# Queries in alternating 64-row blocks, a shared transpose for the last key tiles of two slots, and flat instruction orders

## The diff under test

Own queries are no longer every other block of 128 rows but every other block of 64, and two such blocks make a slot, in the block order 1, 0, 2, 3, 5, 4, 6, 7. In slots 0 and 2 the first 64 rows need the slot's key tile 2s and the last 64 don't; in slots 1 and 3 the last key tile is needed by the last 64 rows only. So GpSimd writes the scaled upper half of tile 2s of slot 0 or 2 into the upper half of the last tile of slot 1 or 3, and one transpose serves both. A pair has 36 blocks to transpose in nine turns, where it had 40 in ten, and the shared ones are multiplied with the values in parts of 64 columns. Two masks are built from row and key positions. GpSimd copies the own columns of the normalised input for the router, which waits for them. There is one buffer of probabilities in place of two, nine buffers of turned blocks in place of six, and the projections of keys and query go to the banks of the scores in place of the ring. The order strings become flat lists with every instruction of every pair written out (name, number, pair), with other places for the expert work; on GpSimd each indirect DMA stands between two scalings. The diff, cut (ACT_ORDER and DVE_ORDER, which are lists of the same kind, are left out):

```diff
+PE_ORDER = """ka.0 kb.0 q.0 lg s3.0 v13 v12 v7 v6 v0 s2.0 v1 v14 v11 s1.0 v9 v10 rk s0.0 ka.1 ov v15 kb.1 v4 v5 v8 v2 t5.0 v3 t0.0 t1.0 t3.0 q.1 t2.0 a0.0 t4.0 t8.0 s3.1 t7.0 t6.0 gt a2.0 a1.0 s2.1 a3.0 a6.0 a5.0 a7.0 s1.1 a4.0 a8.0 s0.1 kb.2 xt0 q.2 ka.2 t5.1 t0.1 t3.1 t1.1 t2.1 t4.1 up0 t8.1 s3.2 a0.1 a4.1 a1.1 a2.1 a5.1 s2.2 t7.1 t6.1 dn0 s0.2 s1.2 o.0 q.3 kb.3 xt1 xt2 ka.3 t2.2 t0.2 up1 t4.2 t5.2 a3.1 a6.1 a7.1 a8.1 t8.2 t3.2 t1.2 s3.3 xt3 up2 dn1 up3 t7.2 s2.3 t6.2 dn2 o.1 s0.3 s1.3 a0.2 a4.2 a3.2 a2.2 a1.2 a6.2 a5.2 a7.2 a8.2 xt4 kb.4 q.4 t5.3 t0.3 t1.3 ka.4 t8.3 t4.3 up4 t3.3 t2.3 s3.4 a0.3 a4.3 t6.3 dn3 s2.4 t7.3 xt5 o.2 dn4 s1.4 s0.4 a5.3 a1.3 a6.3 a2.3 a3.3 a7.3 a8.3 xt6 ka.5 t0.4 t1.4 xt7 q.5 t3.4 t2.4 t5.4 kb.5 t8.4 t4.4 up5 s3.5 up6 up7 dn5 s2.5 t6.4 t7.4 xt8 a0.4 a6.4 a1.4 a2.4 a3.4 a4.4 s0.5 s1.5 xt9 xt10 dn6 up8 ka.6 kb.6 a5.4 a7.4 a8.4 t0.5 o.3 t4.5 t2.5 q.6 xt11 t5.5 dn7 t1.5 dn8 t8.5 up9 t3.5 up10 s3.6 up11 t6.5 dn9 dn10 s2.6 t7.5 dn11 o.4 a0.5 a2.5 s0.6 s1.6 a1.5 a4.5 a3.5 a6.5 a5.5 ka.7 kb.7 t3.6 t0.6 q.7 t4.6 t5.6 a7.5 a8.5 t8.6 t1.6 t2.6 s3.7 a0.6 a3.6 a1.6 s2.7 o.5 a5.6 t6.6 t7.6 s0.7 s1.7 a6.6 a4.6 a2.6 a7.6 a8.6 t0.7 t5.7 t2.7 t3.7 t1.7 o.6 t4.7 a0.7 a1.7 a4.7 a2.7 a3.7 a5.7 t6.7 t7.7 t8.7 a6.7 a7.7 a8.7 tc o.7"""
...
+POOL_ORDER = """rw4 rw5 ow lv4 lv3 lv2 lv5 z31.0 z30.0 z20.0 z21.0 z11.0 z10.0 st0 st1 z0.0 z1.0 st2 wl st3 rs st4 z30.1 z31.1 st5 z21.1 z20.1 st6 st7 z10.1 z11.1 st8 st9 z0.1 z1.1 st10 st11 z30.2 z31.2 z21.2 z20.2 z11.2 z10.2 z1.2 z0.2 z31.3 z30.3 z20.3 z21.3 z10.3 z11.3 gd0 z1.3 z0.3 gd1 gd2 z30.4 z31.4 z20.4 z21.4 gd3 gd4 z10.4 z11.4 gd5 z1.4 gd6 z0.4 z30.5 gd7 z31.5 z21.5 z20.5 gd8 z10.5 z11.5 gd9 z0.5 z1.5 gd10 z31.6 z30.6 z21.6 gb0 z20.6 gb1 gb2 z10.6 z11.6 gb3 gb4 gb5 z1.6 z0.6 gb6 gb7 z30.7 gb8 z31.7 z20.7 z21.7 gb9 z11.7 z10.7 gb10 gb11 z0.7 z1.7"""
...
+        own_high = sb("own_high", [P, OWN], F32R)
+        own_low = sb("own_low", [P, OWN], F32R)
...
-        mask = sb("mask", [P, T], BF16)
+        masks = [sb(f"mask{h}", [P, T], BF16) for h in range(2)]
         other = sb("other", [P, 1])
+        row_at_p = sb("row_at_p", [P, 2])
+        key_at = sb("key_at", [P, 2, 2, HALF])
...
-        probs = [[sb(f"probs{s}{h}", [P, row_at(SLOTS)]) for h in range(2)] for s in range(2)]
-        TURNED = 6
+        probs = [sb(f"probs{h}", [P, row_at(SLOTS)]) for h in range(2)]
+        TURNED = 9
...
-        FAR, NEAR = (2, 3), (0, 1)
-
-        def blocks_of(slots):
-            last = [j for j in range(2 * slots[1] + 2)]
-            both = [j for j in last if j <= 2 * slots[0] + 1]
-            only = [j for j in last if j > 2 * slots[0] + 1]
-            return ([[(h, s, j) for h in range(2) for s in slots] for j in both]
-                    + [[(h, slots[1], j) for h in range(2) for j in only]])
-
-        TURNS = blocks_of(FAR) + blocks_of(NEAR)
-        FAR_TURNS = len(blocks_of(FAR))
+        def both_heads(slots, j):
+            return [(h, s, j) for h in range(2) for s in slots]
+
+        def shared_tile(h, s):
+            return (h, s, None)
+
+        def slots_of(turn):
+            h, s, j = turn
+            return (s, s + 1) if j is None else (s,)
+
+        TURNS = ([both_heads((2, 3), j) for j in (0, 1, 2, 3, 5)]
+                 + [[shared_tile(0, 2), shared_tile(1, 2), *both_heads((3,), 4)],
+                    both_heads((0, 1), 1),
+                    [shared_tile(0, 0), shared_tile(1, 0), *both_heads((1,), 0)],
+                    both_heads((3,), 6) + both_heads((1,), 2)])
         NT = len(TURNS)
...
-        PE_ORDER = """
-            v8 out:-3 v13 v11:-1 v15 dnb:-1 dnc:-1 k0:+1 k1:+1 t9:-2 a4:-2 a6:-2 rk a2:-2 v5:+1 a7:-2 a9:-2 v1:+1
-            a8:-2 sc2 v10 t1:-1 t5:-1 q:+1 t0:-1 t3:-1 tc:-8 v4:+1 ov sc1 sc0 t6:-1 lg:+2 v0 t2:-1 v14 xta a0:-1 a1:-1
-            a5:-1 a3:-1 t8:-1 v6 v3:+1 xtb t7:-1 v7 t4:-1 upa gt xtc sc3:+1 upb dna upc v2:+1 v9:+1 v12:+1"""
-        ACT_ORDER = """
...
+        PROJ_BANKS = {"ka": scores[0][:, 0:BANK], "q": scores[0][:, BANK:2 * BANK], "kb": scores[1][:, 0:BANK]}
+        START = [("x", 0, 0), ("x", 1, 0)]
+        USES = START + [entry for entry in PE_PROGRAM if entry[0] in USED]
         AT = {key: n for n, key in enumerate(USES)}
...
-        def own_columns(t):
-            return t[:, :].rearrange("p (s two c) -> p s two c", two=2, c=P)[:, :, 0, :]
+        def own_columns(t, first=0, end=SLOTS):
+            return t[:, 2 * P * first:2 * P * end].rearrange("p (j two c) -> p j two c", two=2, c=HALF)[:, :, 0, :]
...
             def scale(pair, s, h):
-                at = probs_of(pair, s, h)
-                pool.wait_ge(inverted[s], pair + 1)
-                i = 2 * s + h
-                nc.gpsimd.tensor_scalar(at, at, row_inv[:, pair % 2, i:i + 1], 1.0, ALU.mult, ALU.mult).then_inc(scaled[s], 1)
+                at = probs_of(s, h)
+                pool.wait_ge(inverted, INVERT_AT["i", s, pair])
+                inv = row_inv[:, pair % 2, 2 * s + h:2 * s + h + 1]
+                if s % 2 == 0:
+                    tile, last = slice(2 * s * P, (2 * s + 1) * P), slice((2 * s + 3) * P, (2 * s + 4) * P)
+                    pool.wait_ge(scaled, SCALE_AT["z", of_block(s + 1, h), pair])
+                    nc.gpsimd.tensor_scalar(probs_of(s + 1, h)[0:HALF, last], at[0:HALF, tile], inv[0:HALF, :], 1.0,
+                                            ALU.mult, ALU.mult).then_inc(scaled, 1)
+                    if s == 0:
+                        at = at[:, P:2 * P]
+                    else:
+                        pool.wait_ge(scaled, SCALE_AT["z", of_block(s, h), pair] - 1)
...
+            def copy_own():
+                pool.wait_ge(x_high, 2)
+                for c in range(2):
+                    pool.wait_ge(*freed("x", c, 0))
+                for own, every in ((own_high, xh), (own_low, xl)):
+                    nc.gpsimd.tensor_copy(own[:, :].rearrange("p (j c) -> p j c", c=HALF), own_columns(every).bitcast(F32)).then_inc(own_copied, 1)
...
             def project(kind, pair):
-                key = (kind, 0, pair)
                 w = Q_ if kind == "q" else K_
+                to = PROJ_BANKS[kind]
                 pe.wait_ge(w_split[PART_OF[w, (FIRST if pair == 0 else LATER).start]], 1)
-                empty(*key)
+                if pair > 0:
+                    s, h = {"ka": (1, 0), "q": (0, 0), "kb": (1, 1)}[kind]
+                    pe.wait_ge(maxed, MAX_AT["m", of_block(s, h), pair - 1])
...
                 if s == 3:
-                    for kind in ("k0", "q", "k1"):
-                        pe.wait_ge(*freed(kind, 0, pair))
+                    pe.wait_ge(low_made, max(LOW_AT["l" + kind, 0, pair] for kind in PROJ))
                     if pair > 0:
-                        for earlier in (1, 0):
-                            pe.wait_ge(maxed[earlier], 2 * pair)
-                if s == 2:
-                    pe.wait_ge(maxed[3], 2 * pair + 2)
-                if s < 2:
-                    pe.wait_ge(maxed[2], 2 * pair + 2)
+                        pe.wait_ge(maxed, MAX_AT["m", of_block(0, 1), pair - 1])
...
             def turn(pair, n):
                 key = ("t", n, pair)
-                group = range(FAR_TURNS) if n < FAR_TURNS else range(FAR_TURNS, NT)
-                if nth(PE_ORDER, "t", n, pair, group) == 0:
-                    for s in (FAR if n < FAR_TURNS else NEAR):
-                        pe.wait_ge(scaled[s], 2 * pair + 2)
+                pe.wait_ge(scaled, max(SCALE_AT["z", of_block(s, turned_tile[0]), pair] for turned_tile in TURNS[n] for s in slots_of(turned_tile)))
                 empty(*key)
                 for b, (h, s, j) in enumerate(TURNS[n]):
-                    last = nc.tensor.transpose(bank(*key)[:, b * P:(b + 1) * P], probs_of(pair, s, h)[:, j * P:(j + 1) * P], ident[:, :])
+                    tile = probs_of(s, h)[:, j * P:(j + 1) * P] if j is not None else probs_of(s + 1, h)[:, (2 * s + 3) * P:(2 * s + 4) * P]
+                    last = nc.tensor.transpose(bank(*key)[:, b * P:(b + 1) * P], tile, ident[:, :])
...
             def attend(pair, n):
-                first = nth(PE_ORDER, "a", n, pair, range(NT)) == 0
-                final = nth(PE_ORDER, "a", n, pair, range(NT)) == NT - 1
...
-                    if runs and runs[-1][0] == (j, h):
-                        runs[-1][2] += 1
+                    if j is None:
+                        runs.append([2 * s, h, b * P, HALF, s * P])
+                        runs.append([2 * s + 3, h, b * P + HALF, HALF, (s + 1) * P + HALF])
+                        continue
+                    same = [run for run in runs if run[:2] == [j, h] and run[2] + run[3] == b * P]
+                    if same:
+                        same[0][3] += P
                     else:
-                        runs.append([(j, h), b, 1, s])
-                runs.sort(key=lambda run: run[0])
-                for (j, h), b, count, s in runs:
```

(140 more changed lines are left out.)

277 lines of the change are left out of this document (135 added, 142 removed).

## The computation

```python
# x: (4, 1024, 128); query_mat, key_mat, value_mat: (128, 16, 64); linear_m1: (1024, 128)
xn = _layernorm(x, axis=-1)
q = jnp.einsum('btc,chd->bhtd', xn, query_mat)
k = jnp.einsum('btc,chd->bhtd', xn, key_mat)
v = jnp.einsum('btc,chd->bhtd', xn, value_mat)
w = jnp.einsum('bhtd,bhzd->bhtz', q, k) * 64 ** 0.5
w = jnp.where(causal, w, -jnp.inf)
w = jax.nn.softmax(w, axis=-1)
o = jnp.einsum('bhtz,bhzd->bhtd', w, v)
attn = jnp.einsum('btc,cz->btz', o.transpose(0, 2, 1, 3).reshape(4, 1024, -1), linear_m1)
# beside it, on the same xn: a shared expert, 31 routed experts (the best 3 for each token,
# 128 -> 128 -> 128 with a gelu), gated and summed, plus xn
out = x + attn + ffn
```

## Where the time went without the edit

| | |
|---|---|
| time, median of 3 runs | 206.25 us (205.29 to 226.4) |
| span of the profiled execution, its slowest core (core 2) | 205.8 us |
| spans of the 8 cores | 199.2 to 205.8 us |
| TensorE matmul (PE) busy | 189.6 us, 92% |
| TensorE weight load (PEld) busy | 146.1 us, 71% |
| VectorE (DVE) busy | 138.5 us, 67% |
| ScalarE (ACT) busy | 134.5 us, 65% |
| GpSimd (POOL) busy | 104.0 us, 51% |
| chain that ended last: PE, DVE, DMA, ACT | 82%, 11%, 3%, 2% |

### One profiled run, no edit

One profiled execution on the slowest core, in us unless ns is written; L12 is line 12 of the kernel. 1 busy time (PEld: TensorE's weight loads), 2 busy tenths in 40 slices (PEclk: granted clock), 3 DMA queues, 4 the chain that ended last, 5 costly groups with the idle time before them and its releaser, 6 DMA issues.

```text
span 205.8 us, 3960 instructions; the slowest of 8 cores (199.2 to 205.8 us)
## 1 busy us (share of the span) xinstructions
PE 189.6 (92%) x1449; PEld 146.1 (71%) x1449; DVE 138.5 (67%) x354; ACT 134.5 (65%) x298; POOL 104.0 (51%) x131
## 2 busy tenths in 40 slices
PE   7499887699999999999999699999999999999891
PEld 2378665468768788787897478978787777777560
DVE  0746779968777762777656756568746788679642
ACT  2358564939957863878686657788767774885210
POOL 7354700598899470130077747235150689895400
PEclk9969999969999999999999889999999999999999
DMA  4700999901103233611343133221003110110001
GB/s 125 251 38 1 292 277 327 297 29 41 38 16 101 77 107 98 209 76 54 102 128 107 51 110 97 77 102 29 26 0 130 28 35 19 50 29 0 0 5 51
DMA packets 9171, 18.68 MB, mean 91 GB/s; under 512 B 1728, under 2 KB 3680, under 8 KB 8896
## 3 DMA queue, kind: packets, MB, share of 16 engines
q1 hardware_dynamic: 7136, 14.93, 22.7%
q0 software_dynamic: 1296, 3.02, 5.3%
q10 hardware_dynamic: 720, 0.48, 0.7%
HBM read 11.87 MB, written 6.55 MB: 90 GB/s over the span
## 4 chain that ended last, share of the span: by engine, by line
PE 82%; DVE 11%; DMA 3%; ACT 2%; issue 1%; POOL 0%; DVEq 0%
PE ring L663 18%; PE o_ps L685 17%; PE scores L650 15%; PE ring L754 6%; PE ring L767 5%; PE ring L617 3%; PE ring L612 3%; DMA x_sb<-x 3%; PE ring L741 2%; PE ring L613 2%; DVE w_raw L1181 2%; DVE probs L1026 2%; PE ring L626 2%; PE ring L628 1%; PE ring L627 1%; DVE turned L1035 1%
## 5 line engine op out<-in xcount | busy, mean ns | idle before, releaser
L506 POOL TENSOR_SCALAR probs<-probs,row_inv 128x1024 f32<-128x1024 f32 (+3 forms) x64 | 50.2, 797 | 47.0 <-DVE row_inv L1031 46.5
L1026 DVE CUSTOM_DVE_ANT_0 probs<-scores,mask 128x1024 f32<-128x1024 f32 (+3 forms) x64 | 50.6, 818 | 16.9 <-PE scores L650 16.4
L885 ACT ACTIVATE probs<-probs,neg_max 128x1024 f32<-128x1024 f32 (+3 forms) x64 | 52.7, 824 | 9.5 <-DVE neg_max L1026 9.5
L663 PE MATMUL ring<-ident,probs 128*128 128x128 f32 x320 | 44.2, 281 | 1.7 <-ACT turned L855 1.6
L663 PEld LDWEIGHTS ring<-ident,probs 128*128 128x128 f32 x320 | 35.9, 142 | 10.1 <-issue 3.9
L685 PE MATMUL o_ps<-turned,v_all 128*64 128x256 f32 (+1 forms) x384 | 38.1, 348 | 0.0
L650 PE MATMUL scores<-k_parts,q_parts 64*128 64x512 f32 (+1 forms) x288 | 35.2, 377 | 2.6 <-DVE neg_max L1026 2.6
L855 ACT ACTIVATE turned<-ring 128x512 f32<-128x512 f32 x40 | 23.0, 596 | 18.8 <-PE ring L663 15.2
L1035 DVE COPY turned<-ring 128x512 f32<-128x512 f32 x40 | 26.7, 684 | 10.9 <-PE ring L663 10.9
L650 PEld LDWEIGHTS scores<-k_parts,q_parts 64*128 64x128 f32 x288 | 24.9, 189 | 11.8 <-issue 6.7
L685 PEld LDWEIGHTS o_ps<-turned,v_all 128*64 128x64 f32 x384 | 23.9, 137 | 9.6 <-issue 2.7
(11 more groups left out here) (152 smaller groups left out, 260.2 us busy)
## 6 DMA issues: line engine op xcount, KB each, us to landing
w_ring<-w SPq DMA_DIRECT2D x7, 514.0 KB, 7.8
tokens<-xs SPq DMA_DIRECT2D x10, 256.0 KB, 2.8
xs<-w_ring SPq DMA_DIRECT2D x2, 1024.0 KB, 10.2
ys<-xn SPq DMA_DIRECT2D x7, 256.0 KB, 3.4
ys<-third_result SPq DMA_DIRECT2D x3, 256.0 KB, 2.0
xs<-w_ring SPq DMA_DIRECT2D x1, 640.0 KB, 12.0
w_raw<-wv SPq DMA_DIRECT2D x2, 256.0 KB, 6.9
w_raw<-wm SPq DMA_DIRECT2D x1, 512.0 KB, 4.6
```

The costliest lines, as they stand in the source:

```text
L506: nc.gpsimd.tensor_scalar(at, at, row_inv[:, pair % 2, i:i + 1], 1.0, ALU.mult, ALU.mult).then_inc(scaled[s], 1)
L663: last = nc.tensor.transpose(bank(*key)[:, b * P:(b + 1) * P], probs_of(pair, s, h)[:, j * P:(j + 1) * P], ident[:, :])
L885: nc.scalar.activation(probs_of(pair, s, h), probs_of(pair, s, h), ACT.Exp, bias=neg_max[:, pair % 2, i:i + 1], scale=-1.0, accum_out=row_ ...
L1026: nc.vector.tensor_tensor_reduce(probs_of(pair, s, h), score_bank(s, h), mask[:, T - width:T], -1.0, -2 * NEG, ALU.add, ALU.min, neg_max[: ...
```

## Expected

TensorE, over 90% busy, was taken to set the end, so its time removed and its waits count. The sum was 206.25 - 4.4 - 0.8 + 0.5 - 2 + 1.5 = 201 us, in 195 to 208 us.

## On the chip

Faster: a run takes 4.8% less time than it did.

| | before | after |
|---|---|---|
| time, median | 206.47 us | 195.65 us (195.6 to 195.76) |
| ratio of the times | | 0.9524, 95% interval 0.9494 to 0.9553 |
| profiled execution | 206.25 us | 195.62 us |
| its span by core | 199.2 to 205.8 us | 188.3 to 193.9 us |
| slowest core, TensorE busy | 189.6 us | 181.3 us |

The kernel is 4.8% faster by the ratio, which is 9.8 us; the two medians lie 10.8 us apart (206.25 us stood ahead for before; one more execution makes it 206.47 us). Executions in which one die, or a pair of cores, took longer at a lower clock are left out of ratios and comparisons (among them one of four of the kernel before, 7 of 11 and 5 of 6 of two kernels with the sharing undone, 4 of 6 with the indirect DMAs in bunches), so that for one of the kernels a single time is left.

The account below looks back on a forecast made before the run.

Parts of the forecast that it names:

- Transposes: On TensorE, 4 of 40 transposes dropped for each of 8 pairs, 32 at 0.138 us: -4.4 us.
- Product with the values: On TensorE, 64 products of 256 columns go (-8.5 us), 128 of 64 columns come (+7.7 us): net -0.8 us.
- Orders and buffers: TensorE's waits: flat order wins back about 2 us; single probability buffer and projections in score banks return about 1.5 us.
- The start: At the kernel's start, the router's matmuls wait for two GpSimd copies, and masks are built: +0.5 us.
- The rival, 211 us: At seven pair boundaries, scores wait for the previous pair's turns, 1.5 us each, 10.5 us; slower by over 2%: chance 0.14.

## Afterwards

### Why the prediction was right, and where it missed

The forecast was 201.0 us, in 195 to 208 us, with 0.58 on faster by over 2%. The kernel took 195.65 us, 4.8% less: the direction was right, and the time lies at the lower end of the range. Two gains of the sum were much too small, by 6.8 us together, and one cost was too small, by 2.2 us. That the time lies inside the range is luck in part: without the cost at the start, which the forecast hadn't seen at its size, the kernel took 192.64 us, below 195.

**The main cause.** The sharing of the last key tiles of two slots gives most of the gain. With the sharing alone undone, the kernel took 0.9906 of the time before, against 0.9524 with it: 7.9 us. TensorE, which sets the end, was then busy 185.5 us instead of 178.0 us on cores at full clock. It is TensorE's time that pays: with the shared transposes merely issued twice, and no more evictions, its transposes were busy 42.2 us instead of 38.8 us and 3.7 us came back (1.7 to 5.7 us by the interval of that kernel). No run takes the product with the values apart from the transposes' evictions; its share is read from busy time.

**Transposes, forecast as 32 fewer at 0.138 us, -4.4 us.** Right: their busy time fell from 43.3 to 38.8 us between cores at full clock, 0.14 us each.

**Product with the values, forecast to shrink by a tenth in columns but hardly in time, -0.8 us.** This step failed. The product measured -2.5 us between the kernels, 38.1 to 35.6 us, and -3.4 us (39.0 to 35.6 us, 9%) against the kernel with the sharing undone. So its time went nearly with its columns, 256 x 256 + 128 x 128 = 81,920 before and 192 x 256 + 128 x 128 + 128 x 64 = 73,728 after: 0.48 ns for each column in the kernel with the sharing undone and in the kernel after. The forecast had priced each width by its own busy time over its count, and that is not what one instruction adds where widths alternate. The 256- and 128-column groups of before hold 33.9 and 9.7 us, together 43.6 us, but the line as a whole is busy for 38.1 us. After, the three groups hold 43.7 us and the line 35.6 us. Shared time grew from 5.5 to 8.1 us with the narrow pieces, so a sum by widths shows no win at all.

**Orders and buffers, forecast as -2 us for waits won back and +1.5 us for one buffer of probabilities and projections in score banks.** This was the term furthest off. With the router's wait at the start taken out, the kernel with the sharing undone took 200.75 us (one time), against 205.45 us for the kernel before on the same chip: -4.7 us, where the forecast nets -0.5. On cores at full clock TensorE's idle time from 20 to 40 us fell from 4.4 us before to 0.0 us in that kernel, and over the whole span from 14.5 to 9.7 us; the forecast had read only a part of that stretch. No run parts the orders from the buffers. What is seen of the single buffer is small: in the kernel after TensorE waited 1.1 us for scaled probabilities on the slowest core.

**The start, forecast as +0.5 us.** It cost 2.7 us: with GpSimd's two copies moved ahead of a rounding that waits for a weight load, the kernel took 192.64 us. The copies themselves last only 1.2 us; the forecast left out the queue that they stand in, and the clock: TensorE idled 2.8 us on core 5, and was then granted 0.50 of its clock from 16 to 25 us. With the copies moved, TensorE's idle time on the slowest core hardly changed (12.6 to 12.2 us), while its busy time fell from 181.3 to 177.9 us.

Together: -7.9 for the sharing - 4.7 + 2.7 = -9.9 us, against 206.47 x 0.0476 = 9.8 us measured. The three are differences among much the same times, so that they add up is no further proof.

**The rival, 211 us: with one buffer, each pair's scores wait for the turns of the pair before.** It didn't happen: 1.5 us at each of seven pair boundaries, 10.5 us, were feared, but from 40 us to its end TensorE waited 1.1 us for scaled probabilities and 1.0 us for row maxima on the slowest core. What the new orders do depend on is when GpSimd scales. With the indirect DMAs bunched two to five at a time, and all else as in the change, the kernel took 215.5 to 216.8 us. A bunch of four held ready rows on GpSimd for 4.9 us. The kernel before has such bunches and took 206 us, so the spreading need not be a gain by itself; that it makes up for the missing second buffer is likely, but no run with two buffers and bunches shows it.

**What stays open.** Which entries of the orders, or which of the buffers, bring the 4.7 us. Two attempts to carry a piece into the kernel before made it 1.5% and 1.2% slower: the placing of the rows behind four row maxima sent the wait from the scores to the first turns, and with the first scatters moved as well it went on to 60 us. Both left TensorE idle for 3.6 of the 4.4 us from 20 to 40 us, so they didn't test that stretch as a whole. Before, its waits there on core 6 are 2.6 us for row maxima at the scores, and twice 0.6 us for an eviction from the ring of banks, once by a projection that no longer uses the ring after the change, so the banks may have a part in it. Open too is the stall that the kernel before shows on die 0 near 113 us: TensorE waits 1.6 to 1.9 us for an eviction on all four cores, the clock on core 2 averages 0.69 from 115 to 120 us, and die 1 has none of it. No core of the changed kernel idles between 105 and 130 us by more than 0.01 us; no run took the stall apart.

### What to carry to other kernels

Where one engine is busy nine tenths of the time, count the work that leaves it, but take its price from the busy time of all forms of its line together, here by columns, as the time in which forms overlap is counted twice. When a small operation is put into an in-order queue, look at what stands ahead of it: 1.2 us of copies behind a load cost 2.7 us, nearly all of it as lost clock on the slowest core. Judge an engine off the critical path by the longest run of other work in front of what the critical engine needs, not by its mean load: at 54% load, bunches of indirect DMAs cost 20 us.

### What the runs showed of the hardware

An indirect DMA holds GpSimd for 0.95 to 1.22 us, and the next starts 0.3 us later, so twelve in a row would be about 15 us, an estimate from these durations, of an engine that the profile calls half idle. A wait of 2.8 us at the start was followed by 9 us at 0.50, the 1.2 GHz level, though TensorE was busy all the time from 16 us on; on core 6 of the same execution a gap of 0.4 us at that place left the clock at 1.00. In the bunched kernel gaps of 2.0 us at 56.6 us and 1.7 us at 66.5 us went with a mean clock of 0.79 from 56.6 to 64.8 us and 0.78 from 64.8 to 70 us, so short waits far into a kernel can go with lost clock too. The length of a gap alone doesn't tell. On core 0 of the changed kernel a gap of 1.2 us was followed by 0.50 from 16 to 19 us, while with the copies moved ahead gaps of 0.2, 1.1 and 1.7 us between 12 and 19 us left core 7 at 1.00. In the kernel before gaps of 1.7 and 1.9 us near 113 us left cores 0 and 1 at 1.00, and cores 2 and 3, with 1.6 and 1.9 us, averaged 0.93 from 105 to 130 us.
